# Products of layers 0 to 2 cut into four column tiles of 32 outputs, and fp32 instead of three fp32r terms in two layers

## The chip, the cores and the metric

The kernel runs on one core of a Trainium2 chip. The metric is the device time of one execution in microseconds (us); differences of a few per cent are read from several executions. Profiles are of one execution. The kernel's engines are TensorE (PE, with PEld for the loading of its weights), VectorE (DVE), ScalarE (ACT), GpSimd (POOL) and the queue of SyncE (SP), which issues transfers.

## The reference

Eight sequences of 128 steps and 128 channels (x), a condition of 8 x 128 and one low-rank factor go through four residual layers, each `x = x + ffn(cond(x))`. All is in float32.

```
# layer 0
c = (silu(x @ w1) * (x @ w3) @ w2 + routed(gelu experts, top 2 of 8)) / 3
x = x + sum over top 2 of 8 experts of  square(relu(c @ w1e)) @ w2e
# layer 1: a recurrence over 128 steps, then top 2 of 8 experts
z = sigmoid(x_t @ W_z + h @ U_z + cond @ C_z + b_z)
r = sigmoid(x_t @ W_r + h @ U_r + cond @ C_r + b_r)
h = (1 - z) * h + z * tanh(x_t @ W + (r * h) @ U + cond @ C + b)
x = x + sum_e weight_e * (gelu(h @ W1[e] + b1[e]) @ W2[e] + b2[e])
# layer 2: y = gelu(x @ W.T + low rank + bias), then top 2 of 8 experts as in layer 1
# layer 3: h_t = tanh(x_t @ Wx + b + h_{t-1} @ Wh), then three routings over 12 matrices
```

The inner width of layer 1's and layer 2's experts is 512, and all eight experts are computed for all tokens and weighed afterwards. Which experts a token takes depends on sums near ties, so the products that lead to a routing are kept at float32 accuracy.

## The kernel before

The 1,024 tokens are cut into four chunks of 32 steps (CT = 32, N = 256 tokens in a chunk, P = 128). The program writes out by hand a list of units, UNITS. A unit is a part of one layer for one chunk: stream "C" and "F" are the two halves of layer 0, "A" is layer 1's experts and "B" is layer 2's. Every engine walks through the same list in slots. In slot n TensorE does the up products of unit n (`project`) and the down products of unit n - 2 (`down`), and beside them the steps of a recurrence: those of layer 1 (`gru_gates_of` with two products and `gru_cand_of` with one, one step in a slot from layer 1 on) and, in the last third, those of layer 3 (`rnn_step`, one product each, two steps in a slot). Layer 3's experts follow at the end (`l3`), with the rest of its recurrence between them.

All of TensorE's products go through `mm`, which issues one matmul with the whole width of 128 outputs; a float32 product shows in the trace as two weight loads and two MATMULs. Three kinds matter here:

- plain float32: the downs of all layers, layer 0's ups, the recurrences, the scores. Moving columns are 256 for ups and for the downs of layers 1 and 2, 128 for layer 0's downs, 8 for a step of a recurrence.
- `mm3`, three products of the rounded type fp32r (`F32R`), one load and one MATMUL each: the ups of layers 1 and 2, and layer 3's. Weights and inputs are split beforehand into a high and a low part: high x high, low x high, high x low.
- single fp32r products, where the operands are exact in that type (`sel_pair` with `pair_w`, and the bias of layers 1 and 2).

For `mm3` the up weights of layers 1 and 2 land in `l1_up_raw` and `l2_up_raw`. ScalarE copies each of the 16 expert blocks to the high part (`up_high`, in the slots UP_HI_SLOTS), and GpSimd (layer 1) or VectorE (layer 2, `up_low`) subtracts it for the low part. `split_l1` and `layer_sums` split the input in the same way. TensorE waits for `up_split` before an expert of the first chunk. Results of ups lie in the PSUM banks U, of downs in Y, of the recurrences in ZR and HH, of small products in M. `transpose_tiles` turns layer 0's sums with TensorE.

Of the kernel before, what the change touches and what calls it, by code (L numbers as in the profile page):

```python
# [11 lines left out]
P = 128  # L12
B, T, D = 8, 128, 128
CT = 32
# [11 lines left out]
RSQRT2 = 0.5 ** 0.5  # L26

# [35 lines left out]
UP_HI_SLOTS = [8, 9] + [14 + e for e in range(E - 2)], [A_START + 4 + 2 * e for e in range(E)]  # L63
# [133 lines left out]
def adaln_ffn_program(nc, a, out):  # L197
    with ExitStack() as ctx:
# [57 lines left out]
        l1_x, l2_x = parts("l1_x", [P, N]), parts("l2_x", [P, N])  # L256
# [23 lines left out]
        with ExitStack() as layers:  # L280
            with ExitStack() as raw:
                l2_up_raw = sb("l2_up_raw", [P, E, F], scope=raw)
            l2_up_lo = sb("l2_up_lo", [P, E, F], F32R, scope=layers)
            l2_dn = sb("l2_dn", [P, E, Q, D], scope=layers)
# [6 lines left out]
        with ExitStack() as layers:  # L291
            with ExitStack() as raw:
                l1_up_raw = sb("l1_up_raw", [P, E, F], scope=raw)
            l1_up_lo = sb("l1_up_lo", [P, E, F], F32R, scope=layers)
            l1_dn_first = sb("l1_dn_first", [P, E // 2, Q, D], scope=layers)
            l1_up_hi = sb("l1_up_hi", [P, E, F], F32R, scope=layers)
            l1_dn_last = sb("l1_dn_last", [P, E // 2, Q, D], scope=layers)
# [28 lines left out]
        l2_up_hi = sb("l2_up_hi", [P, E, F], F32R)  # L326
# [7 lines left out]
        up = (l1_up_hi, l1_up_lo), (l2_up_hi, l2_up_lo)  # L334
# [94 lines left out]
        up_hi, up_split = sem("up_hi"), (sem("l1_up_split"), sem("l2_up_split"))  # L429
# [80 lines left out]
        def _(sp):  # L510
# [12 lines left out]
            sp.dma_start(l1_up_raw[:, :, :], a["L1_ffn_W1"].rearrange("e d f -> d e f")).then_inc(ld_up[0], 16)  # L523
# [6 lines left out]
            sp.dma_start(l2_up_raw[:, :, :], a["L2_ffn_w1"].rearrange("e d f -> d e f")).then_inc(ld_up[1], 16)  # L530
# [80 lines left out]
        def _(pool):  # L611
# [126 lines left out]
        def _(sc):  # L738
# [100 lines left out]
            def up_high(n):  # L839
                for l in range(2):  # L840
                    if n not in UP_HI_SLOTS[l]:
                        continue
                    e = UP_HI_SLOTS[l].index(n)
                    if e == 0:
                        sc.wait_ge(ld_up[l], 16)
                        if l == 1:
                            sc.wait_ge(y_full, DOWNS.index(AT["C", 5, CHUNKS - 1]) + 1)
                    nc.scalar.activation(up[l][0][:, e, :], (l1_up_raw, l2_up_raw)[l][:, e, :], ACT.Copy).then_inc(up_hi, 1)

# [18 lines left out]
            for n in range(A_START):  # L868
                for quarter in range(4):
# [30 lines left out]
                    if quarter == 3:  # L900
                        up_high(n)
            for n in range(A_START, SLOTS):
# [14 lines left out]
                up_high(n)  # L917
# [45 lines left out]
        def _(dve):  # L963
# [99 lines left out]
            def split_l1(step):  # L1063
# [8 lines left out]
                own(v.tensor_copy(l1_x[0][:, cols], src))  # L1072
                tt(l1_x[1][:, cols], src, l1_x[0][:, cols], ALU.subtract).then_inc(l1_split, 1)
# [157 lines left out]
            def up_low(n):  # L1231

                if n - 1 in UP_HI_SLOTS[1]:
                    e = UP_HI_SLOTS[1].index(n - 1)
                    dve.wait_ge(up_hi, E + e + 1)
                    tt(l2_up_lo[:, e, :], l2_up_raw[:, e, :], l2_up_hi[:, e, :], ALU.subtract).then_inc(up_split[1], 1)

# [104 lines left out]
            def layer_sums(n):  # L1342
# [143 lines left out]
            for n in range(A_START):  # L1486
                for quarter in range(4):
# [20 lines left out]
                    if quarter == 3:  # L1508
                        up_low(n)
            for n in range(A_START, SLOTS):  # L1510
# [21 lines left out]
                up_low(n)  # L1532
# [62 lines left out]
        def _(pe):  # L1595
            def mm(out, lhsT, rhs, start=True, stop=True, shared=False):
                return nc.tensor.matmul(out, lhsT, rhs, start=start, stop=stop, skip_group_check=shared)  # L1597

            def mm3(out, lhsT, rhs, first, last, shared=False):
# [37 lines left out]
            def router_c():  # L1637
                pe.wait_ge(ld_first, 16 * FIRST)
                pe.wait_ge(consts, 4)
                mm(M[0][:, 0:B], cond[:, :], ident[0:B, 0:B])  # L1640
                mm(M[0][:, B:B + 3 * E + 1], ones_row[:, 0:P], rows[:, :])
                mm(M[0][:, 64:64 + E], l0f_rw_in[:, :], ident[0:E, 0:E]).then_inc(m_full, 1)
# [4 lines left out]
                for i in range(T * B // P):  # L1647
                    mm(M[1][:, at(i * E, P)], xT[:, i * P:(i + 1) * P], rows_again[0])
                pe.wait_ge(set_up, 1)
                last = mm(M[1][:, at(T * B // P * E, P)], cond_tok[:, :], rows_again[1])  # L1650
# [6 lines left out]
            def later_set_up():  # L1657
                pe.wait_ge(ld_small, 16 * SMALL)
                m = bank("mid", 0)
                nc.tensor.transpose(m[:, 0:P], l2_v[:, :], ident[:, :])  # L1660
                nc.tensor.transpose(m[:, P:2 * P], l2_w_in[:, :], ident[:, :]).then_inc(m_full, 1)
                m = bank("mid", 1)
                pe.wait_ge(set_up, 2)
                mm(m[0:40, 0:3 * D], cond_tok[:, 0:40], gru_c[:, :]).then_inc(m_full, 1)

            def address_set_up():
                m = bank("mid", 2)
                mm(m[:, 0:2 * E * Q], b1_in[:, :], ident[0:2 * E * Q, 0:2 * E * Q])
                mm(m[0:DA, 256:256 + NR3 * E3], l3_u_in[:, :], ident[0:NR3 * E3, 0:NR3 * E3]).then_inc(m_full, 1)


            def score_set_up():
                pe.wait_ge(m_free, m_of("mid", 2) + 1)
                m = bank("mid", 3)
                mm(m[:, 0:NR3 * E3], l3_p_in[:, :], l3_uT[:, :]).then_inc(m_full, 1)
# [25 lines left out]
            def rnn_inputs(c):  # L1701
# [3 lines left out]
                mm(ZR[:, 0:N], rnn_w[:, 0, :], x3[:, at(c * N, N)], True, False, True)  # L1705

            def rnn_step(step):
                if step:
                    pe.wait_ge(rnn_h, step)
                mm(ZR[:, at(step % CT * B, B)], rnn_w[:, 1, :], h3[:, at(step * B, B)], False, False, True).then_inc(rnn_pre, 1)  # L1710
# [11 lines left out]
            def project(n, halves=(0, 1)):  # L1722
# [5 lines left out]
                for h in halves:  # L1728
                    u = U[n % 2][:, h * N:(h + 1) * N]
                    if stream in "AB":  # L1730
                        cols = at((2 * i + h) % Q * P, P)
                        last = mm3(u, [w[:, i // 2, cols] for w in up[stream == "B"]],
                                   [x[:, :] for x in (l1_x, l2_x)[stream == "B"]], True, True)
                    elif stream == "F":
                        last = mm(u, l0f_up[:, at((2 * i + h) * P, P)], c0[k % 2][:, :])
                    else:
                        w = l0_w13[:, i, h * P:(h + 1) * P] if i < 2 else l0_up[:, 2 * (i - 2) + h, :]
                        last = mm(u, w, xT[:, k * N:(k + 1) * N])
# [3 lines left out]
            def project_waits(n):  # L1742
# [15 lines left out]
                if stream in "AB" and k == 0 and i % 2 == 0:  # L1758
# [259 lines left out]
```

## Time and profile before

| | |
|---|---|
| times of the runs | 597.16, 599.69, 599.95 us |
| median | 599.69 us |
| span of the profiled execution | 597.6 us |
| TensorE busy | 586.4 us, 98% |
| row of weight loads busy | 540.9 us, 91% |
| VectorE, ScalarE, GpSimd busy | 336.0, 287.3, 137.6 us |

The span is from the first to the last instruction of the profiled execution; the page gives no other time of that execution. Busy times of TensorE overlap, since loads run beside MATMULs and the recorded end of a MATMUL is modelled: what a product takes is read from the distances between starts.

### The profile page before, as it was taken

To read this page: it belongs to the slowest core of one execution; us is meant where nothing else is said; L and a number is where in the kernel's file an instruction comes from. 1 tells how busy PE (TensorE), PEld (TensorE's weight loads), DVE (VectorE), ACT (ScalarE), POOL (GpSimd) and SP (SyncE) were. 2 spreads that over 40 slices of the span, in tenths; PEclk is the share of its full clock that TensorE was granted. 3 is DMA by queue.
4 is the path that set the end of the run, shared out by engine and by line. 5 is a ranking of instruction groups with operands and counts; after the bars stand their busy time and mean duration, and the time that the engine had idled before them with its cause. 6 is when DMAs were issued, how large, how long until landed. Compare 5 with 4: busy or idle time off the path is not lost.

```text
span 597.6 us, 11463 instructions
## 1 busy us (share of the span) xinstructions
PE 586.4 (98%) x4002; PEld 540.9 (91%) x4002; DVE 336.0 (56%) x1070; ACT 287.3 (48%) x955; POOL 137.6 (23%) x468
## 2 busy tenths in 40 slices
PE   8989999999999999999999999999999999999997
PEld 8779888899999999999999999989999899898996
DVE  3784645764554354454644555379795763775414
ACT  2466655655655455555555566666733323312210
POOL 3236233212222222222222220000211321312410
PEclk9999999999999999999999999999999999999999
DMA  9999900002001111001020021380503002002000
GB/s 251 310 318 130 79 5 1 2 2 72 1 1 32 43 36 38 1 5 68 5 69 2 0 73 69 75 141 2 177 1 107 6 6 108 4 6 106 10 0 10
DMA packets 55315, 35.45 MB, mean 59 GB/s; under 512 B 29993, under 2 KB 48985, under 8 KB 54745
## 3 DMA queue, kind: packets, MB, share of 16 engines
q1 hardware_dynamic: 52848, 33.93, 24.1%
q10 hardware_dynamic: 2408, 0.78, 0.7%
q8 instruction: 32, 0.52, 0.4%
q14 instruction: 27, 0.21, 0.1%
HBM read 34.06 MB, written 0.64 MB: 58 GB/s over the span
## 4 chain that ended last, share of the span: by engine, by line
PE 88%; DVE 7%; issue 2%; ACT 2%; POOL 1%; DVEq 0%; POOLq 0%
PE Y L1597 36%; PE U L1597 33%; PE ZR L1597 8%; PE HH L1597 8%; PE M L1597 3%; DVE acc_a L976 2%; DVE cmp_a L968 0%; ACT L816 0%; PE M L1613 0%; DVE rh L976 0%; DVE h L1077 0%; ACT cand_keep L781 0%; DVE acc_b L976 0%; DVE l_x_lo L968 0%; DVE h_gru L1060 0%
## 5 line engine op out<-in xcount | busy, mean ns | idle before, releaser
L803 ACT ACTIVATE gated<-U,b1T 128x256 f32<-128x256 f32 x256 | 106.7, 472 | 0.0
L1597 PE MATMUL U<-l_x_hi,l_up_hi 128*128 128x256 f32 x256 | 83.4, 326 | 0.0
L1060 DVE TENSOR_TENSOR_SCAN h_gru<-blend,cand_keep 128x16 f32<-128x16 f32 x128 | 25.2, 197 | 96.4 <-ACT cand_keep L781 83.5
L685 POOL TENSOR_SCALAR blend<-zr_s 128x8 f32<-128x8 f32 x128 | 26.5, 207 | 216.7 <-ACT zr_s L777 216.7
L785 ACT ACTIVATE h<-ZR,rnn_b 128x8 f32<-128x8 f32 x128 | 34.3, 268 | 78.5 <-PE ZR L1597 76.9
L1597 PE MATMUL U<-l_x_lo,l_up_hi 128*128 128x256 f32 x256 | 72.0, 281 | 0.0
L1597 PE MATMUL U<-l_x_hi,l_up_lo 128*128 128x256 f32 x256 | 71.6, 280 | 0.0
L1597 PE MATMUL Y<-gated,l_dn 128*128 128x256 f32 x256 | 69.6, 396 | 0.0
L781 ACT ACTIVATE cand_keep<-HH 128x8 f32<-128x8 f32 x128 | 22.9, 179 | 91.9 <-PE HH L1597 91.7
L1597 PE MATMUL U<-scaled_hi,l_up_hi 128*128 128x256 f32 x192 | 57.5, 299 | 0.0
L1597 PE MATMUL U<-scaled_lo,l_up_hi 128*128 128x256 f32 x192 | 54.2, 282 | 0.0
L1597 PE MATMUL U<-scaled_hi,l_up_lo 128*128 128x256 f32 x192 | 54.1, 282 | 0.0
L1597 PEld LDWEIGHTS HH<-h_gru,gru_u 128*128 128x128 f32 x256 | 46.5, 190 | 6.6 <-DVE h_gru L1060 1.0
L1597 PEld LDWEIGHTS ZR<-h,rnn_w 128*128 128x128 f32 x256 | 43.3, 189 | 6.9 <-ACT h L785 2.5
L1597 PEld LDWEIGHTS U<-l_x_hi,l_up_lo 128*128 128x128 f32 x256 | 48.7, 190 | 0.1
L1597 PEld LDWEIGHTS U<-l_x_hi,l_up_hi 128*128 128x128 f32 x256 | 48.6, 190 | 0.1
L1597 PEld LDWEIGHTS U<-l_x_lo,l_up_hi 128*128 128x128 f32 x256 | 48.1, 188 | 0.0
L976 DVE SCALAR_TENSOR_TENSOR acc_a<-Y,mix,acc_a 128x128 f32<-128x128 f32 x96 | 33.7, 351 | 24.7 <-PE Y L1597 22.0
L1597 PEld LDWEIGHTS Y<-gated,l_dn 128*128 128x128 f32 x256 | 44.0, 191 | 3.8 <-issue 0.2
L1597 PEld LDWEIGHTS HH<-rh,gru_u 128*128 128x128 f32 x256 | 39.1, 188 | 9.1 <-DVE rh L976 7.5
L1597 PE MATMUL ZR<-h_gru,gru_u 128*128 128x8 f32 x256 | 47.1, 256 | 0.0
L1597 PE MATMUL HH<-rh,gru_u 128*128 128x8 f32 x256 | 39.5, 227 | 2.0 <-DVE rh L976 1.5
(280 smaller groups left out, 1363.0 us busy)
## 6 DMA issues: line engine op xcount, KB each, us to landing
l_bc<-dw SPq DMA_DIRECT2D x4, 1536.0 KB, 6.3
stage<-L_ffn_W_dram SPq DMA_DIRECT2D x4, 768.0 KB, 15.4
w_raw<-L_ffn_W_dram SPq DMA_DIRECT2D x12, 256.0 KB, 5.5
l_bc<-dmix SPq DMA_DIRECT2D x9, 256.0 KB, 3.8
l_bc<-dmix SPq DMA_DIRECT2D x3, 768.0 KB, 5.2
l_up_raw<-L_ffn_W_dram SPq DMA_DIRECT2D x1, 2048.0 KB, 11.7
l_up_raw<-L_ffn_w_dram SPq DMA_DIRECT2D x1, 2048.0 KB, 13.4
l_weighted<-dmix SPq DMA_DIRECT2D x3, 512.0 KB, 4.7
```

What stands on the lines that cost most here:

```text
L685: nc.gpsimd.tensor_scalar(z_part, zr_s[:, 0, :], 0.5, 0.5, ALU.mult, ALU.add)
L781: nc.scalar.activation(cand, HH[:, at(N + step % CT * B, B)], ACT.Tanh).then_inc(gru_cand, 1)
L785: nc.scalar.activation(h3[:, at((step + 1) * B, B)], ZR[:, at(step % CT * B, B)], ACT.Tanh, bias=rnn_b[:, 0:1]).then_inc(rnn_h, 1)
L803: last = nc.scalar.activation(gated[:, n % 4, h * N:(h + 1) * N], U[n % 2][:, h * N:(h + 1) * N], ACT.Gelu, bias=b1T[:, col:col + 1])
L976: return v.scalar_tensor_tensor(out=out, in0=in0, scalar=scalar, in1=in1, op0=op0, op1=op1)
L1060: v.tensor_tensor_scan(out=h_gru[:, at(step % CT * 2 * B, 2 * B)], data0=blend[:, :], data1=cand_keep[:, :], initial=0.0, op0=ALU.mult, op ...
L1597: return nc.tensor.matmul(out, lhsT, rhs, start=start, stop=stop, skip_group_check=shared)
```

## The change

A new function `tmm` takes the place of `mm` in everything that TensorE does before layer 3's experts, the turning of x at the start left out. It cuts the weights into pieces of 32 columns and issues one matmul for each, into the 32 PSUM partitions that belong to it, all with the same moving operand. The ups of layers 1 and 2 become one plain float32 product instead of three of fp32r, so the splits of weights and inputs go, with their slots and semaphores; TensorE now waits once for each layer's up weights to land. The single fp32r products are read as float32. Memory keeps its places (`l1_spare`, `l2_spare`). In layer 3's experts nothing changes: `rnn_inputs`, `rnn_step` and `l3_scores` get the product to use as an argument, `tmm` before and `mm` there.

```diff
+TILE_M = 32
...
-UP_HI_SLOTS = [8, 9] + [14 + e for e in range(E - 2)], [A_START + 4 + 2 * e for e in range(E)]
...
-        l1_x, l2_x = parts("l1_x", [P, N]), parts("l2_x", [P, N])
+        l1_x, l2_x = sb("l1_x", [P, N]), sb("l2_x", [P, N])
...
-            sp.dma_start(l1_up_raw[:, :, :], a["L1_ffn_W1"].rearrange("e d f -> d e f")).then_inc(ld_up[0], 16)
+            sp.dma_start(l1_up[:, :, :], a["L1_ffn_W1"].rearrange("e d f -> d e f")).then_inc(ld_up[0], 16)
...
-            for e in range(E):
-                pool.wait_ge(up_hi, e + 1)
-                if e:
-                    pool.wait_ge(up_split[0], e)
-                nc.gpsimd.tensor_tensor(out=l1_up_lo[:, e, :], in0=l1_up_raw[:, e, :], in1=l1_up_hi[:, e, :],
-                                        op=ALU.subtract).then_inc(up_split[0], 1)
-            pool.wait_ge(up_split[0], E)
...
-                    nc.scalar.activation(up[l][0][:, e, :], (l1_up_raw, l2_up_raw)[l][:, e, :], ACT.Copy).then_inc(up_hi, 1)
...
-                own(v.tensor_copy(l1_x[0][:, cols], src))
-                tt(l1_x[1][:, cols], src, l1_x[0][:, cols], ALU.subtract).then_inc(l1_split, 1)
+                v.tensor_copy(l1_x[:, cols], src).then_inc(l1_split, 1)
...
-                    tt(l2_up_lo[:, e, :], l2_up_raw[:, e, :], l2_up_hi[:, e, :], ALU.subtract).then_inc(up_split[1], 1)
...
-                    own(v.tensor_copy(l2_x[0][:, :], l2_in[:, :]))
-                    tt(l2_x[1][:, :], l2_in[:, :], l2_x[0][:, :], ALU.subtract).then_inc(m_free, 1)
+                    v.tensor_copy(l2_x[:, :], l2_in[:, :]).then_inc(m_free, 1)
...
+            def tmm(out, lhsT, rhs, start=True, stop=True, shared=False):
+
+                cols = lhsT.shape[-1]
+                for col in range(0, cols, TILE_M):
+                    part = at(col, min(TILE_M, cols - col))
+                    last = mm(out[part, :], lhsT[:, part], rhs, start, stop, shared)
+                return last
...
-                    last = nc.tensor.transpose(bank[:, i * P:(i + 1) * P], acc[:, i, :], ident[:, :])
+                    last = tmm(bank[:, i * P:(i + 1) * P], acc[:, i, :], ident[:, :])
...
-                    mm(bank, pair_w[:, g * D:(g + 1) * D], sel_pair[:, :], g != 2, False, True)
-                    mm(bank, gru_w[:, g, :], x1[:, at(chunk * N, N)], False, False, True)
+                    tmm(bank, pair_w[:, g * D:(g + 1) * D].bitcast(F32), sel_pair[:, :].bitcast(F32), g != 2, False, True)
+                    tmm(bank, gru_w[:, g, :], x1[:, at(chunk * N, N)], False, False, True)
...
-                    mm((ZR, HH)[g][:, at(step % CT * B, B)], gru_u[:, g, :], h, False, False, True).then_inc(gru_zr, 1)
+                    tmm((ZR, HH)[g][:, at(step % CT * B, B)], gru_u[:, g, :], h, False, False, True).then_inc(gru_zr, 1)
...
-                mm(HH[:, at(N + step % CT * B, B)], gru_u[:, 2, :], rh[:, :], False, False, True).then_inc(gru_hh, 1)
+                tmm(HH[:, at(N + step % CT * B, B)], gru_u[:, 2, :], rh[:, :], False, False, True).then_inc(gru_hh, 1)
...
-                        last = mm3(u, [w[:, i // 2, cols] for w in up[stream == "B"]],
-                                   [x[:, :] for x in (l1_x, l2_x)[stream == "B"]], True, True)
+                        last = tmm(u, up[stream == "B"][:, i // 2, cols], (l1_x, l2_x)[stream == "B"][:, :])
                     elif stream == "F":
-                        last = mm(u, l0f_up[:, at((2 * i + h) * P, P)], c0[k % 2][:, :])
+                        last = tmm(u, l0f_up[:, at((2 * i + h) * P, P)], c0[k % 2][:, :])
...
-                if stream in "AB" and k == 0 and i % 2 == 0:
-                    pe.wait_ge(up_split[stream == "B"], i // 2 + 1)
+                if stream in "AB" and (i, k) == (0, 0):
+                    pe.wait_ge(ld_up[stream == "B"], 16)
...
-                    last = mm(Y[j % 2][:, cols], w[:, q, :], gated[:, n % 4, at(h * N, N)], q == 0, q == Q - 1)
+                    last = tmm(Y[j % 2][:, cols], w[:, q, :], gated[:, n % 4, at(h * N, N)], q == 0, q == Q - 1)
...
-                        mm(m[:, 0:N], b2[l][:, :], (combT_a, combT_b)[l][:, :]).then_inc(m_full, 1)
+                        tmm(m[:, 0:N], b2[l][:, :].bitcast(F32), (combT_a, combT_b)[l][:, :].bitcast(F32)).then_inc(m_full, 1)
...
-            for c in range(2):
-                rnn_inputs(c + 2)
-                l3(c, lambda s, c=c: rnn_step((c + 2) * CT + s), True)
+            for c in range(2):
+                rnn_inputs(c + 2, mm)
+                l3(c, lambda s, c=c: rnn_step((c + 2) * CT + s, mm), True)
```

Every other `mm` of layers 0 to 2 (layer 0's downs, the scores, the small products of set-up, layer 2's inner products, the fillers of Y) becomes `tmm` in the same way.

## Rows read from the trace of the kernel before

**Rows 1.** The page's busy times: engine, busy us (share of the span), instructions.
```profile
PE 586.4 (98%) x4002; PEld 540.9 (91%) x4002; DVE 336.0 (56%) x1070; ACT 287.3 (48%) x955; POOL 137.6 (23%) x468
```

**Rows 2.** TensorE's waits: line waited for, us in total, times, longest.
```profile
PE HH L1597 <- POOL ident L614: 1.6, 1, 1.6
...
PE M L1597 <- DVE l_x_lo L968: 0.6, 1, 0.6
```

**Rows 3.** Busy times by stage: layer 0, layers 1 and 2, layer 3.
```profile
8.15:126.70 118.55, 114.52 (x781) 101.37 (x780) 73.65 (x285) 65.77 (x187) 37.14 (x121) 1.00 0.66 125
126.70:436.80 310.10, 308.76 (x2142) 290.51 (x2142) 170.18 (x584) 182.28 (x664) 59.50 (x294) 1.00 0.16 44
436.80:597.60 160.80, 156.53 (x1052) 142.73 (x1050) 91.56 (x202) 37.76 (x102) 35.33 (x27) 1.00 0.10 34
```

**Rows 4.** Timeline of TensorE in layer 0: start, us until the last end, records merged.
```profile
19.00 1.05 PE L1597 MATMUL Y<-l_dn,gated 128*128 128x128 f32 x8
19.89 1.03 PE L1597 MATMUL U<-h,l_up 128*128 128x256 f32 x4
20.76 1.05 PE L1597 MATMUL Y<-l_dn,gated 128*128 128x128 f32 x8
```

**Rows 5.** Timeline of TensorE in layer 3, 48 MATMULs from first to last.
```profile
527.25 0.28 PE L1597 MATMUL U<-scaled_hi,l_up_hi 128*128 128x256 f32 x1
...
533.00 0.28 PE L1597 MATMUL U<-scaled_hi,l_up_hi 128*128 128x256 f32 x1
```

**Rows 6.** Timeline of TensorE, one slot of layer 1.
```profile
161.50 0.28 PE L1597 MATMUL HH<-h_gru,gru_u 128*128 128x8 f32 x2
...
161.86 0.36 PE L1597 MATMUL U<-l_x_hi,l_up_hi 128*128 128x256 f32 x1
...
162.66 0.28 PE L1597 MATMUL HH<-rh,gru_u 128*128 128x8 f32 x2
162.79 1.11 PE L1597 MATMUL Y<-gated,l_dn_last 128*128 128x256 f32 x4
163.74 0.28 PE L1597 MATMUL HH<-h_gru,gru_u 128*128 128x8 f32 x2
```

**Rows 7.** Timeline of the weight loads in the same slot.
```profile
161.61 0.30 PEld L1597 LDWEIGHTS ZR<-h_gru,gru_u 128*128 128x128 f32 x2
161.83 0.19 PEld L1597 LDWEIGHTS U<-l_x_hi,l_up_hi 128*128 128x128 f32 x1
```

**Rows 8.** ScalarE by line and form: xcount, busy us, mean ns, idle before.
```profile
L848 ACT ACTIVATE l_up_hi<-l_up_raw 128x512 fp32r<-128x512 f32 x16 | 9.9, 626 | 0.0
```

**Rows 9.** The tile l_up_raw: the issue of layer 2's transfer, and the landings.
```profile
L530 SPq DMA_DIRECT2D l_up_raw<-L_ffn_w_dram x1: 3454/3454/3454, 25.3 to 25.3; - x1
...
DMA to landing us min/median/max: 11.7/12.6/13.4
```

**Rows 10.** Weight loads around a product of 40 outputs: timeline, and by form.
```profile
25.50 0.15 PEld L1597 LDWEIGHTS M<-gru_c,cond_tok 128*40 128x40 f32 x2 [0.17 <-issue]
26.27 0.51 PEld L1597 LDWEIGHTS U<-h,l_up 128*128 128x128 f32 x3 [0.62 <-DVE silu L976]
...
L1597 PEld LDWEIGHTS M<-gru_c,cond_tok 128*40 128x40 f32 x2 | 0.2, 114 | 0.2 <-issue 0.2
```

**Rows 11.** TensorE by form until 436.8 us: xcount, busy us, mean ns.
```profile
L1597 PE MATMUL U<-l_x_hi,l_up_hi 128*128 128x256 f32 x256 | 83.4, 326 | 0.0
...
L1597 PE MATMUL Y<-gated,l_dn 128*128 128x256 f32 x256 | 69.6, 396 | 0.0
L1597 PE MATMUL ZR<-h_gru,gru_u 128*128 128x8 f32 x256 | 47.1, 256 | 0.0
...
L1597 PE MATMUL Y<-l0f_dn,gated 128*128 128x128 f32 x192 | 28.3, 284 | 1.1 <-DVE acc_a L976 1.1
...
L1597 PE MATMUL HH<-sel_pair,pair_w 128*128 128x256 f32 x8 | 3.7, 467 | 0.0
```

More of the change, by code:

```diff
@@ L280, in adaln_ffn_program @@
         with ExitStack() as layers:
-            with ExitStack() as raw:
-                l2_up_raw = sb("l2_up_raw", [P, E, F], scope=raw)
-            l2_up_lo = sb("l2_up_lo", [P, E, F], F32R, scope=layers)
+            l2_up = sb("l2_up", [P, E, F], scope=layers)
             l2_dn = sb("l2_dn", [P, E, Q, D], scope=layers)
@@ L291, in adaln_ffn_program @@
         with ExitStack() as layers:
-            with ExitStack() as raw:
-                l1_up_raw = sb("l1_up_raw", [P, E, F], scope=raw)
-            l1_up_lo = sb("l1_up_lo", [P, E, F], F32R, scope=layers)
+            l1_up = sb("l1_up", [P, E, F], scope=layers)
             l1_dn_first = sb("l1_dn_first", [P, E // 2, Q, D], scope=layers)
-            l1_up_hi = sb("l1_up_hi", [P, E, F], F32R, scope=layers)
+            sb("l1_spare", [P, E, F], scope=layers)
             l1_dn_last = sb("l1_dn_last", [P, E // 2, Q, D], scope=layers)
@@ L899, in _ @@
                         table_of(ACT.Gelu)
-                    if quarter == 3:
-                        up_high(n)
             for n in range(A_START, SLOTS):
@@ L1639, in router_c @@
                 pe.wait_ge(consts, 4)
-                mm(M[0][:, 0:B], cond[:, :], ident[0:B, 0:B])
-                mm(M[0][:, B:B + 3 * E + 1], ones_row[:, 0:P], rows[:, :])
-                mm(M[0][:, 64:64 + E], l0f_rw_in[:, :], ident[0:E, 0:E]).then_inc(m_full, 1)
+                tmm(M[0][:, 0:B], cond[:, :], ident[0:B, 0:B])
+                tmm(M[0][:, B:B + 3 * E + 1], ones_row[:, 0:P], rows[:, :])
+                tmm(M[0][:, 64:64 + E], l0f_rw_in[:, :], ident[0:E, 0:E]).then_inc(m_full, 1)
                 pe.wait_ge(x_rest, 2)
@@ L1647, in router_c @@
                 for i in range(T * B // P):
-                    mm(M[1][:, at(i * E, P)], xT[:, i * P:(i + 1) * P], rows_again[0])
+                    tmm(M[1][:, at(i * E, P)], xT[:, i * P:(i + 1) * P], rows_again[0])
                 pe.wait_ge(set_up, 1)
-                last = mm(M[1][:, at(T * B // P * E, P)], cond_tok[:, :], rows_again[1])
+                last = tmm(M[1][:, at(T * B // P * E, P)], cond_tok[:, :], rows_again[1])
                 last.then_inc(m_full, 1)
@@ L1731, in project @@
                         cols = at((2 * i + h) % Q * P, P)
[L1732 to L1733 removed]
+                        last = tmm(u, up[stream == "B"][:, i // 2, cols], (l1_x, l2_x)[stream == "B"][:, :])
                     elif stream == "F":
[L1735 removed]
+                        last = tmm(u, l0f_up[:, at((2 * i + h) * P, P)], c0[k % 2][:, :])
                     else:
                         w = l0_w13[:, i, h * P:(h + 1) * P] if i < 2 else l0_up[:, 2 * (i - 2) + h, :]
[L1738 removed]
+                        last = tmm(u, w, xT[:, k * N:(k + 1) * N])
                 if 1 in halves:
@@ L1784, in fill_y @@
                 pe.wait_ge(y_free, j - 1)
-                mm(Y[j % 2][:, 0:P], ident[:, :], ident[:, :])
+                tmm(Y[j % 2][:, 0:P], ident[:, :], ident[:, :])
             def down(n, halves=(0, 1)):
@@ L1807, in down @@
                         if stream == "C" and i == 1:
-                            last = mm(y[:, t * D:(t + 1) * D], hid, l0_w2[:, h, :], h == 0, h == 1)
+                            last = tmm(y[:, t * D:(t + 1) * D], hid, l0_w2[:, h, :], h == 0, h == 1)
                         elif stream == "C":
-                            last = mm(y[:, (2 * t + h) * D:(2 * t + h + 1) * D], hid, l0_dn[:, 2 * (i - 2) + h, :])
+                            last = tmm(y[:, (2 * t + h) * D:(2 * t + h + 1) * D], hid, l0_dn[:, 2 * (i - 2) + h, :])
                         elif i < 2:
-                            last = mm(y[:, (2 * t + h) * D:(2 * t + h + 1) * D], hid, l0f_dn[:, 2 * i + h, :])
+                            last = tmm(y[:, (2 * t + h) * D:(2 * t + h + 1) * D], hid, l0f_dn[:, 2 * i + h, :])
                         else:
-                            last = mm(y[:, t * D:(t + 1) * D], hid, l0f_dn[:, 2 * i + h, :], h == 0, h == 1)
+                            last = tmm(y[:, t * D:(t + 1) * D], hid, l0f_dn[:, 2 * i + h, :], h == 0, h == 1)
                 if 1 in halves:
@@ L1829, in logits @@
                 for t, xt in enumerate(tiles(x)):
-                    last = mm(m[:, t * E:(t + 1) * E], xt, gate_w[:, int(stream == "B"), :])
+                    last = tmm(m[:, t * E:(t + 1) * E], xt, gate_w[:, int(stream == "B"), :])
                 last.then_inc(m_full, 1)
@@ L1846, in sums_l0 @@
                     for t, x in enumerate(tiles(c0[k % 2])):
-                        last = mm(m[:, t * E:(t + 1) * E], x, l0f_rw[:, :])
+                        last = tmm(m[:, t * E:(t + 1) * E], x, l0f_rw[:, :])
                     last.then_inc(m_full, 1)
@@ L1867, in l2_pre @@
                     pe.wait_ge(z_scaled, k + 1)
-                    mm(bank_of("zp", k)[:, 0:N], l2_uT[:, :], z1m[:, :], False, True, True).then_inc(pre_full, 1)
+                    tmm(bank_of("zp", k)[:, 0:N], l2_uT[:, :], z1m[:, :], False, True, True).then_inc(pre_full, 1)
             def l2_inner(n):
@@ L1874, in l2_inner, with l3_scores @@
                     m, x = bank("zp", k), x1[:, at(k * N, N)]
-                    mm(m[:, 0:N], pair_w[:, 3 * D:], sel_pair[:, :], True, False, True)
+                    tmm(m[:, 0:N], pair_w[:, 3 * D:].bitcast(F32), sel_pair[:, :].bitcast(F32), True, False, True)
                     pe.wait_ge(summed[0], k + 1)
-                    mm(m[:, 0:N], l2_wT[:, :], x, False, False, True)
-                    mm(m[:, N:], l2_v[:, :], x, False, True, True).then_inc(m_full, 1)
+                    tmm(m[:, 0:N], l2_wT[:, :], x, False, False, True)
+                    tmm(m[:, N:], l2_v[:, :], x, False, True, True).then_inc(m_full, 1)
             def idle(*_):
                 pass
-            def l3_scores(c, idx, bank):
+            def l3_scores(c, idx, bank, product):
                 pe.wait_ge(l3_ready, 2 * c + 1)
@@ L1887, in l3_scores @@
                 for i in range(TILES):
-                    last = mm(bank[:, i * NR3 * E3:(i + 1) * NR3 * E3], l3_in[:, i * P:(i + 1) * P], l3_sT[:, :])
+                    last = product(bank[:, i * NR3 * E3:(i + 1) * NR3 * E3], l3_in[:, i * P:(i + 1) * P], l3_sT[:, :])
                 last.then_inc(m_full, 1)
@@ L1892, in l3_first @@
                 if n == L3_SCORE:
-                    l3_scores(0, m_of("score", 0), bank_of("score", 0))
+                    l3_scores(0, m_of("score", 0), bank_of("score", 0), tmm)
             for n in range(A_START):
@@ L1927, in _ @@
                     if step % CT == 0:
-                        rnn_inputs(step // CT)
-                    rnn_step(step)
+                        rnn_inputs(step // CT, tmm)
+                    rnn_step(step, tmm)
                 sums_l0(n)
@@ L1934, in _ @@
                 for step in rnn[1:]:
-                    rnn_step(step)
+                    rnn_step(step, tmm)
                 l2_inner(n)
```

46 lines of the change are left out of this document (14 added, 32 removed).

## Prediction

> **What bounds the kernel now.** I read the page's busy times first [rows 1]: TensorE is busy for 586.4 of the span's 597.6 us, and the row of its weight loads for 540.9. The table of TensorE's waits [rows 2] says that this is real: eight rows, 6.9 us together, so it starves for about 1%. The table by stage [rows 3] gives 118.6 us for layer 0, 310.1 for layers 1 and 2 and 160.8 for layer 3, all at the full clock, and TensorE fills each. So the end is a sum of TensorE's prices, and the question is the price of a product before and after. Recorded durations (0.19 a load, 0.28 to 0.4 a MATMUL) overlap and are no prices; I take the distance between starts.
>
> The timeline of TensorE in layer 0 [rows 4] gives two. A plain fp32 product is two records, one for each half of its weights. Four records of 256 columns last from 19.89 to 20.76: 0.217 each, **0.434 a product**. Eight of 128 columns last from 19.00 to 19.89: 0.111 each, **0.222 a product**. In layer 3, 48 fp32r MATMULs start between 527.25 and 533.00 [rows 5]: 0.12 each, so three terms cost **0.36**.
>
> A slot of layer 1 [rows 6] is 2.24 long: two ups of three terms, two downs of 0.434 and three recurrence products of 8 columns. 2.24 - 0.72 - 0.87 leaves 0.65, **0.22 a recurrence product**, though 8 columns are next to nothing to stream. The loads say why [rows 7]: two loads begin at 161.61 and the next at 161.83, 0.11 each. A long product hides its loads behind 0.217 of streaming; a recurrence product is its two loads.
>
> **What is removed.** Sixteen ScalarE copies of 0.626 [rows 8] and the subtractions on GpSimd and VectorE behind them, and the split of each layer's input. TensorE is fed by other work meanwhile: its only row that names a split is 0.6 us [rows 2]. I count 0 and keep -0.6. The new wait on the up weights is not met late: layer 2's weights are issued at 25.3 and land within 13.4 [rows 9], and layer 1 starts at about 126.8, the border of [rows 3]. Behind it on TensorE's queue would stand the whole stage, so this cover matters, but it is some 88 us thick.
>
> **What is added.** Each product becomes four, of 32 outputs, each in two passes: eight loads and eight MATMULs for two and two. Each MATMUL still streams all 256 columns, so a quarter of the outputs takes as long. Four tiles side by side would therefore give no more than before; everything hangs on how much of them overlaps. No row of this kernel shows two column tiles at once, so the price lies between two ends.
>
> *All four overlap:* 256 columns cost 0.434 as now, 128 columns 0.222. *None overlap:* eight times 0.217 = 1.74, and 0.89.
>
> I take the middle, for a reason in the order. `tmm` issues first tile, first half; first tile, second half; second tile, first half; and so on. The rows show TensorE starting MATMULs one at a time in that order: the second pass of a product begins 0.217 after the first although its load needs only 0.11 [rows 4, 7]. The second half of a tile uses the same 32 columns as the first, so it waits until that has streamed, and what is behind it in the queue waits too. Then only the second half of one tile and the first half of the next run together: one streaming time for each tile, four for a product. **256 columns: 4 x 0.217 = 0.868. 128 columns: 0.444.**
>
> The Trainium skill (TensorE: Matmul & The Clock Gate, Part 3, "What overlaps and what doesn't") says that tiles' MATMULs run concurrently with some 4 ns between starts but start and end strictly in program order; the trace agrees as to the order, no run here shows the concurrency, and by that rule the sum is this middle one.
>
> For products of 8 columns the loads set the price. Two loads of 40 columns last 0.15 together where one lasts 0.114 [rows 10], so the second begins 0.036 after the first: the distance goes with the columns (0.036 for 40, 0.11 for 128), hence an estimate of 0.028 for 32. One after another, eight are 0.22: **no change**. The ends: 0.056 if the four tiles load side by side, 0.22 if not.
>
> Other modes of the array cost little. The 40-output product at 25.50 is followed by a load that begins only at 26.27 [rows 10]; two passes of 384 columns at 0.217/256 are 0.65, so some 0.1 passes with the array empty, and the load is bare (the row names VectorE's silu, so less may be the mode's). That is at most 0.2 a change of mode, now met a few times at the ends of the stages: 1 us, kept out of the sum.
>
> **The sum**, from the counts of records in the stretch before layer 3 [rows 11], two records a product:
> - 758 records of 256 columns in fp32 (13 rows; layer 2's downs are the first), 379 products: + 379 x 0.434 = +164.5
> - 256 ups of layers 1 and 2, three terms to four tiles: 256 x (0.868 - 0.36) = +130
> - 24 single fp32r products that become fp32: 24 x (0.868 - 0.12) = +18
> - 382 records of 128 columns, 191 products: 191 x 0.222 = +42.4
> - 18 transposes by the array, one pass of about 0.11, to 0.444: +6
> - some 480 products of few columns (recurrences, scores): 0
>
> Together +361 on a span of 597.6: 958.6. The runs are 597.2 to 599.95 with median 599.69, 2.1 over this span, and the page gives the profiled execution no other time, so I forecast **960 us**. Layer 3 keeps its 160.8.
>
> Its own range: 880 if the small products fall to 0.056 all the same (480 x 0.164 = -79), 1010 if each of 635 long products loses the 0.08 that the downs lose now behind a recurrence product (162.79 to 163.74 is 0.95 for 0.87, [rows 6]).
>
> **The rivals.**
> *The tiles run free, and short loads overlap (faster).* If each tile has a queue of its own, the second half of tile one holds up nobody, and long products keep 0.434. The ups still lose, 256 x 0.074 = +19, the singles +8, the transposes +2: +29. Recurrences gain up to 0.164 on 480 products, -79. Sum -50, **550 us** at the far end. It decides where a small product falls below 0.16. For it: recurrences are weight loads and nothing else [rows 7], and loads get shorter with columns [rows 10]. Against it: the order of starts [rows 4, 7]. The skill (TensorEngine Tiling (Array Packing), Key Properties) says that tiles operate independently and load and multiply in parallel; this would be that outcome if it holds across both halves of one product, which no run here shows.
>
> *The tiles run free, but loads take turns.* Then only the +29 is left, **629 us**, or anything down to 600 with some loads hidden. For it: eight loads of 0.028 are two of 0.11.
>
> *Nothing overlaps*, because a product of 32 outputs holds the array as one of 128 does, so that the change doesn't do what it says: 379 x 1.3 + 256 x 1.38 + 24 x 1.62 + 191 x 0.67 + 18 x 0.78 = +1027, **1630 us**. For it: the 40-output product streams its 384 columns no faster than a full one [rows 10].
>
> That TensorE stops being the bound has no chance here: other engines had slack [rows 1] and lose work.
>
> **How the numbers follow.** The forecast has 0.53: it follows from the order of starts, which every row shows, but the same-tile wait is inferred. The free tiles with short loads have 0.27, those without 0.15, no overlap 0.05. A measurement of this kernel tells 0.5%, 3 us, from no change. Faster needs the first rival with a small product under about 0.15: 0.26; the band between takes 0.05 from the edge of the first two rivals; slower 0.69. The range goes from 565 to 1010: it leaves out the deepest gain (about 0.06), the forecast's upper tail (0.06) and no overlap (0.05). The likeliest case alone is 880 to 1010.
>
> **What would show it.** In a slot of layer 1: length 2.24 to about 4.1, with an up of eight MATMULs at 0.87 and a down at 0.87; starts in pairs, close together and then some 0.217 apart. Layer 0's downs of four products go from 0.89 to about 1.78. Recurrence products stay near 0.22 of TensorE. Layer 3's f32r distance of 0.12 stays. I am wrong if an fp32 product of 256 columns starts anew every 0.43: then the wait inside a tile isn't there, and the small products alone decide the sign.

## The result, and the profile after

The changed kernel takes **582.73 us** (median of 4 runs, 581.77 to 588.03) where the kernel before takes 599.69: a ratio of 0.9746, 95% interval 0.9698 to 0.9793, so 2.5% faster. The forecast was 960 with a range of 565 to 1010. The time lies in the range, but the likeliest case was wrong in its direction: what came is the first rival, in which the tiles run free, with about a third of the gain that it gave as its far end (550).

The profiled execution took 581.77, its span is 580.0. First the page's busy times of the changed kernel (its helper `mm` is now L1559), then TensorE's waits, then the busy times by stage, as in [rows 1 to 3]:

```profile
PE 549.9 (95%) x11868; PEld 405.8 (70%) x11868; DVE 326.9 (56%) x1050; ACT 268.9 (46%) x939; POOL 128.7 (22%) x460
```
```profile
PE Y L1559 <- issue: 8.9, 5, 2.3
PE HH L1559 <- DVE rh L950: 7.6, 19, 0.7
PE ZR L1559 <- issue: 3.5, 2, 2.2
PE U L1559 <- issue: 1.7, 1, 1.7
...
PE M L1559 <- issue: 0.5, 1, 0.5
```
```profile
6.61:129.97 123.36, 105.56 (x3169) 75.99 (x3169) 71.78 (x281) 58.91 (x178) 27.56 (x115) 0.99 0.61 127
129.97:419.74 289.77, 282.91 (x7631) 182.35 (x7623) 163.13 (x567) 170.77 (x658) 60.99 (x294) 0.99 0.18 49
419.74:580.00 160.26, 156.38 (x1052) 142.72 (x1050) 91.38 (x202) 37.71 (x102) 35.13 (x27) 1.00 0.10 34
```

The matmul records have tripled (4002 to 11868), and yet the weight loads are busy for a quarter less. By stage, against [rows 3]: layer 0, counted from its first up, takes 4.8 us more, layers 1 and 2 together 20.3 less, layer 3 0.5 less. The first up comes at 6.61 here and at 8.15 before, because TensorE's first products run at about half their later pace for a while, longer in some executions than in others: eight products `HH<-ident` just ahead of it take 1.16 here, 2.08 before, and 2.08 also in run 1 below, whose program is the same up to layer 1. So one or two us of layer 0 can differ between executions with no edit behind them. Waits that were hardly there in [rows 2] have appeared: "issue" (TensorE waits for nothing that the profile shows) and the GRU's reset product rh.

A slot of layer 1, TensorE's timeline as in [rows 6]:

```profile
159.09 0.22 PE L1559 MATMUL HH<-h_gru,gru_u 128*32 128x8 f32 x8
159.15 0.23 PE L1559 MATMUL ZR<-h_gru,gru_u 128*32 128x8 f32 x8
159.22 1.05 PE L1559 MATMUL U<-l_x,l_up 128*32 128x256 f32 x16
160.08 0.22 PE L1559 MATMUL HH<-rh,gru_u 128*32 128x8 f32 x8
160.14 1.05 PE L1559 MATMUL Y<-gated,l_dn_last 128*32 128x256 f32 x16
161.01 0.23 PE L1559 MATMUL HH<-h_gru,gru_u 128*32 128x8 f32 x8
```

From one HH<-h_gru to the next the slot is 1.92, where it was 2.24. The two downs are 16 MATMULs, and the next product starts 0.87 after them (160.14 to 161.01): 0.435 each, what one full-width product cost. Sixteen streams of 256 columns in the time of four, so four run at once. The busy times of the tile Y in the first two quarters of that stretch (the stretch, then TensorE, its loads and VectorE, with the number of records in it) say how they start:

```profile
160.14:160.36 0.22, 0.22 (x4) 0.14 (x8) 0.00 (x0) 1.00 0.00 0
160.36:160.57 0.21, 0.21 (x8) 0.13 (x4) 0.00 (x0) 1.00 0.00 0
```

Four MATMULs start in the first 0.22 and four more in the next, while the first four are still on record: one for each tile, if the passes of a tile follow each other. A recurrence product is eight MATMULs, and its successor starts 0.06 later (159.09, 159.15, 159.22); before it was 0.22. Both the named sign of being wrong (a new fp32 product every 0.43) and the rival's far end for a small product (0.056) are here.

In layer 0 the timeline of TensorE shows where the issue waits stand (the first and the last are shown); behind it the busy times between the first five of them (the second figure is the stretch, then each engine's busy time and count):

```profile
16.64 0.52 PE L1559 MATMUL Y<-l_w,gated 128*32 128x128 f32 x10 [1.66 <-issue]
...
70.51 0.64 PE L1559 MATMUL Y<-l_dn,gated 128*32 128x128 f32 x16 [2.33 <-issue]
```
```profile
16.64:22.97 6.33, 5.06 (x127) 4.42 (x127) 4.57 (x19) 1.79 (x3) 2.73 (x4) 1.00 1.06 365
22.97:33.96 10.99, 9.36 (x252) 7.14 (x252) 8.02 (x25) 3.85 (x9) 3.53 (x6) 1.00 1.05 292
33.96:40.55 6.59, 4.88 (x127) 3.57 (x126) 5.36 (x21) 3.25 (x7) 0.00 (x0) 1.00 1.05 352
40.55:47.53 6.98, 4.76 (x126) 3.78 (x127) 2.41 (x8) 4.96 (x7) 0.00 (x0) 1.00 1.26 229
```

The waits are 126 to 127 MATMULs apart, or twice that; with the loads that is 253 records. The last two columns say that the DMA engines are full meanwhile (a mean busy share over 1). The queue that brings instructions, in two stretches of the changed kernel, 8 to 72 us and 75 to 360 us (packets, MB, share of 16 engines):

```profile
q1 hardware_dynamic: 33986, 14.49, 109.9%
...
q8 instruction: 11, 0.18, 1.5%
```
```profile
q1 hardware_dynamic: 7470, 8.08, 9.9%
q8 instruction: 63, 1.03, 1.4%
```

In the first stretch 11 packets of 16 KB come in among 14.5 MB of data, and seven issue waits are met; in the second 63 packets come in, with the data queue at a tenth, and not one is. Of the two waits on ZR, behind layer 0, the longer one, which ends at 382.83, falls where DMA traffic is full once more (a mean share of 1.10, in the busy times below). The other, 1.3 us that end at 364.83, comes behind such a stretch: the share is 1.19 until 361 and 0.02 from 363 on, so this one is not explained by full engines alone.

```profile
380.00:382.00 2.00, 0.60 (x12) 0.12 (x4) 1.95 (x3) 0.00 (x0) 0.00 (x0) 1.00 1.10 184
```

So the reading: one packet carries some 250 instructions, and TensorE waits for it mostly where the weights fill the DMA engines. The Trainium skill (Advanced Engine Details and Errata, "ISA Cache") has a cache line of 16 KB for 256 instructions; the counts above agree.

### The profile page after: what moved, and what is told of

Its sections match the earlier page's. It is cut to its first block, busy times and chain, and to the rows that moved or that the text cites. A ratio compares the mean times of both kernels' runs of the same rounds, so it can differ in the third digit from the quotient of the medians.

```text
span 580.0 us, 27122 instructions
## 1 busy us (share of the span) xinstructions
PE 549.9 (95%) x11868; PEld 405.8 (70%) x11868; DVE 326.9 (56%) x1050; ACT 268.9 (46%) x939; POOL 128.7 (22%) x460
## 4 chain that ended last, share of the span: by engine, by line
PE 78%; DVE 9%; issue 5%; DMA 3%; ACT 2%; SPq 1%; POOL 1%; DVEq 0%; POOLq 0%
PE Y L1559 32%; PE U L1559 32%; PE HH L1559 5%; PE ZR L1559 4%; PE M L1559 4%; DVE acc_a L950 2%; DMA l_bc<-dw 2%; DMA l_dn<-L_cond_W2e_dram 1%; DVE x L942 1%; DVE rh L950 1%; DVE cmp_a L942 1%; DVE product L942 1%; DVE h_gru L1034 0%; DVE cmp_b L942 0%; ACT cand_keep L769 0%
## 5 line engine op out<-in xcount | busy, mean ns | idle before, releaser
L1559 PE MATMUL U<-l_x,l_up 128*32 128x256 f32 x2048 | 137.4, 382 | 0.0
L1559 PEld LDWEIGHTS U<-l_x,l_up 128*32 128x32 f32 x2048 | 60.5, 112 | 19.7 <-issue 0.8
L1559 PE MATMUL Y<-gated,l_dn 128*32 128x256 f32 x1024 | 68.7, 384 | 0.4 <-DVE product L942 0.4
L1559 PEld LDWEIGHTS HH<-rh,gru_u 128*32 128x32 f32 x1024 | 27.0, 108 | 45.3 <-DVE rh L950 38.9
L1559 PE MATMUL U<-scaled_hi,l_up_hi 128*128 128x256 f32 x192 | 57.5, 299 | 0.0
L1559 PE MATMUL U<-scaled_lo,l_up_hi 128*128 128x256 f32 x192 | 54.2, 282 | 0.0
L1559 PE MATMUL U<-scaled_hi,l_up_lo 128*128 128x256 f32 x192 | 54.1, 282 | 0.0
L1559 PEld LDWEIGHTS ZR<-h,rnn_w 128*32 128x32 f32 (+1 forms) x640 | 37.9, 126 | 21.5 <-ACT h L773 6.3
L1559 PEld LDWEIGHTS HH<-h_gru,gru_u 128*32 128x32 f32 x1024 | 32.2, 108 | 20.6 <-DVE h_gru L1034 12.4
L1559 PE MATMUL Y<-l_dn_hi,hid_hi 128*128 128x512 f32 (+1 forms) x100 | 39.8, 400 | 0.2 <-DVE acc_a L950 0.2
L1559 PE MATMUL HH<-rh,gru_u 128*32 128x8 f32 x1024 | 31.6, 181 | 8.8 <-DVE rh L950 7.6
L1559 PEld LDWEIGHTS Y<-gated,l_dn 128*32 128x32 f32 x1024 | 31.3, 111 | 12.2 <-ACT gated L791 1.1
L1559 PE MATMUL Y<-l_dn_lo,hid_hi 128*128 128x512 f32 (+1 forms) x100 | 38.1, 383 | 0.0
L1559 PE MATMUL ZR<-h,rnn_w 128*32 128x8 f32 (+1 forms) x640 | 34.0, 185 | 3.9 <-issue 3.5
```

## The experiments

All times are medians against the kernel before on the same chip. Stages are taken from each run's busy times by stage.

**1. The order of the tiles.** `tile_first` issues the two ups of a slot tile by tile, and the downs likewise:

```
+    for col in range(0, P, TILE_M):
+        part = at(col, TILE_M)
+        for out, lhsT, rhs, start, stop in products:
+            last = mm(out[part, :], lhsT[:, part], rhs, start, stop)
```

> The changed kernel (582.7 us), but in layers 1 and 2 the two ups of a slot are issued together tile by tile (tile 1 of the first product, tile 1 of the second, tile 2 of the first, ...), and the two downs likewise: same work, same tiles, another order. Theory 'a queue for each tile': tiles do not wait for each other, so two ups still take 0.87 and a slot stays near 1.92; total 578 to 592. Rival 'one queue': TensorE starts MATMULs in the order of the program, and the changed kernel is fast only because four different tiles follow each other in it; then tile 1 of the second product waits for tile 1 of the first, everything behind waits too, two products take five times 0.434 instead of two: 2.17 for 0.87, on 256 pairs +333, total about 915.

590.35 us (589.67 to 591.03, two runs), ratio 0.9864 (0.9826 to 0.9903). The rival of one queue, at about 915, is 325 us off and falls. Its timeline of TensorE in a slot of layer 1:

```profile
160.36 0.21 PE L1559 MATMUL HH<-rh,gru_u 128*32 128x8 f32 x3
160.42 0.38 PE L1559 MATMUL Y<-gated,l_dn_last 128*32 128x256 f32 x1
160.42 0.18 PE L1559 MATMUL HH<-rh,gru_u 128*32 128x8 f32 x2
160.45 0.38 PE L1559 MATMUL Y<-gated,l_dn_last 128*32 128x256 f32 x1
160.45 0.18 PE L1559 MATMUL HH<-rh,gru_u 128*32 128x8 f32 x2
160.48 0.38 PE L1559 MATMUL Y<-gated,l_dn_last 128*32 128x256 f32 x1
160.49 0.18 PE L1559 MATMUL HH<-rh,gru_u 128*32 128x8 f32 x1
```

All of HH<-rh is ahead of Y in the program, yet Y's first MATMUL starts at 160.42 and HH<-rh's last at 160.49. A tile goes on to the next product while another is still at the one before. The profiled execution is 9.3 us longer than that of the changed kernel. Layers 1 and 2, the only stage that the edit touches, take 5.3 of it (295.1 for 289.8); the tiles start 0.033 apart in this order, so that a slot probably ends later by what the last tile is behind. The rest is a later start of layer 1 (133.9 for 130.0), from the later first up (8.29) and longer issue waits, and not the order's. The Trainium skill's rule that starts follow the program strictly (TensorE: Matmul & The Clock Gate, Part 3), which the prediction set beside its order of starts, is not what this run shows; its other rule (TensorEngine Tiling (Array Packing), Key Properties), that tiles work independently, is.

**2. Two tiles of 64.** `tiles_64`: `TILE_M = 64`.

> The changed kernel with two tiles of 64 outputs in place of four of 32. Theory 'loads side by side, their length goes with the columns': a recurrence product costs about 0.11 (two passes of 0.056) where four tiles take about 0.06; 0.05 on some 480 small products is +24, less half of the 14.6 us of issue waits because half the instructions are fetched: about 600. Rival 'tiles' loads run side by side at a length of their own': a small product keeps its price, only the issue waits fall: 575. Long products keep 0.434 in both.

580.56 us (578.58 to 582.04), 0.9709 (0.9672 to 0.9746). My theory missed, at about 600; the rival's 575 is nearer. The recurrence product in it, with its successor:

```profile
160.70 0.24 PE L1559 MATMUL HH<-rh,gru_u 128*64 128x8 f32 x4
160.78 1.07 PE L1559 MATMUL Y<-l0f_dn,gated 128*64 128x128 f32 x16
```

It costs 0.08, not 0.11: the price of a load doesn't double with its columns. And no issue wait is left in this run. By stage, layer 0 is 9.8 us shorter than in the changed kernel, and layers 1 and 2 are 6.0 longer (350 small products at 0.02 more would be 7):

```profile
7.25:120.80 113.55, 106.34 (x1589) 81.46 (x1590) 72.05 (x281) 59.23 (x179) 26.96 (x113) 1.00 0.66 134
120.80:416.57 295.77, 294.14 (x3816) 205.44 (x3813) 162.72 (x567) 173.84 (x658) 60.65 (x294) 1.00 0.18 47
```

**3. Full width until the first GRU step.** `late_tiles`:

```
 def tmm(out, lhsT, rhs, ...):
+    if not tiled[0]:
+        return mm(out, lhsT, rhs, start, stop, shared)
...
 if gates is not None:
+    tiled[0] = True
     gru_gates_of(gates)
```

> The changed kernel, but TensorE's products before the first GRU step (about 60 us into the span) at full width; tiles from there on. Theory 'instruction fetch': the issue waits of layer 0 (1.7, 1.3, 1.4, 1.7 and 2.2 us at 16.6, 23.0, 34.0, 40.6 and 47.5) come from four times the instructions fetched while the weights land; they go, and the halved clock at 60 with them: first GRU step near 55 as in the kernel before, total 575 to 577. Rival 'the weights set the pace there': what waited for instructions then waits for data; first GRU step stays near 60, total 582.

575.76 us (574.03 to 578.15), 0.9623 (0.9588 to 0.9659), as the theory of instruction fetch has it. The first GRU product comes at 52.9 (59.6 in the changed kernel, 54.2 before; the 55 named ahead of this run is a candidate product, 0.9 later). The two longest of the issue waits that are left, 6.6 us in all where the changed kernel has 14.6:

```profile
PE Y L1559 <- issue: 4.0, 1, 4.0
PE HH L1559 <- issue: 1.6, 1, 1.6
```

Both come behind the first tiles; the waits have moved to where four times the instructions meet the rest of the weights.

**4. Ups at full width.** `ups_full`: `last = mm(u, ...)` in place of `tmm` for the ups of layers 1 and 2.

> The changed kernel, but the ups of layers 1 and 2 as full-width plain fp32 products between tiled ones: same streaming (0.434 each), two changes between full width and tiles a slot, 512 fewer... that is 1,536 fewer MATMULs. Theory 'a change of tiling is cheap': at most 0.02 each, total 580 to 588. Rival 'a change drains the array': 0.1 to 0.2 each, 256 of them, +26 to +51: 609 to 634.

610.05 us (607.14 to 612.29), 1.0191 (1.0150 to 1.0232): 27.3 us over the changed kernel for 256 changes of tiling, 0.107 each. By stage it is 23.9 in layers 1 and 2 (313.7 for 289.8), 0.093 each. The rival is right, at its low end. Its timeline:

```profile
161.61 0.22 PE L1559 MATMUL HH<-h_gru,gru_u 128*32 128x8 f32 x8
161.67 0.23 PE L1559 MATMUL ZR<-h_gru,gru_u 128*32 128x8 f32 x8
161.83 0.70 PE L1559 MATMUL U<-l_x,l_up 128*128 128x256 f32 x2
```

Between tiles HH<-h_gru hands over after 0.06; from ZR to the full-width U it takes 0.16. The Trainium skill (TensorEngine Tiling (Array Packing), Key Properties, first point) says that a change of tiling mode drains the array; this agrees with it, at a price of about 0.1 here.

**5. No tiles.** `no_tiles`: `TILE_M = 128`, so the change is left with plain fp32 and without splits.

> The changed kernel with a tile size of 128: every product at full width again, in plain fp32, no splits; so the change without its tiles. Theory 'the forecast's terms': ups +19 (256 times 0.074), singles +8, transposes +2, removed splits -0.6 on 599: 627. Rival 'the splits' removal is worth more than 0.6, because ScalarE's and VectorE's work on them stood in the way of layer 0' (the kernel whose early part ran at full width reached the first GRU step at 52.9, the kernel before at 55.05): 2 less, and the singles cost less than thought: 618 to 623.

620.40 us (618.95 to 621.66), 1.0366 (1.0330 to 1.0403). That is in the rival's band, though its reason of the splits isn't borne out (see the removed splits below). Layer 0, then layers 1 and 2:

```profile
6.82:126.60 119.78, 116.75 (x802) 104.16 (x801) 72.62 (x283) 61.78 (x179) 27.16 (x114) 1.00 0.63 127
126.60:457.07 330.47, 330.36 (x1908) 299.38 (x1908) 162.81 (x567) 179.43 (x656) 59.76 (x294) 1.00 0.15 41
```

Against [rows 3], layers 1 and 2 take 20.4 more (the ups, forecast at 19, and some singles), layer 0 1.2 more. The tiles alone are therefore worth 620.4 - 582.7 = 37.7.

**6. Recurrences alone in tiles.** `small_only`: the kernel before, with `tmm` for the products of `gru_gates_of`, `gru_cand_of` and, ahead of layer 3, `rnn_step`.

> The kernel before, with only the recurrences' products of 8 columns in four tiles; ups, downs and all else as before. Four changes of tiling a slot in layers 1 and 2, two a GRU product in layer 0. Theory 'every change of tiling costs about 0.1' (the run with full-width ups: 27 us for 256 changes): 128 slots by 4 by 0.1 = +51, layer 0 another +13, and the small products give back 51 (352 of them from 0.172 to 0.081, downs 7, layer 0 12): 612. Rival 'a change hides under the load that a small product waits for anyway': the price falls away on most of them: 550 to 570.

617.31 us (617.08 to 619.24), 1.0322 (1.0290 to 1.0355), 5 over the theory and far from the rival: the changes of tiling cost more than the small products give. Layers 1 and 2 take 329.3 for 310.1.

**7. All but the ups in tiles.** `ups_f32r`: the kernel before, every product of layers 0 to 2 in `tmm` except `mm3` of the ups.

> The kernel before with all products of layers 0 to 2 in four tiles except the ups of layers 1 and 2, which stay at full width with three fp32r terms and their splits. Theory 'prices add': the run with full-width plain ups (610), less 256 times 0.074 for three terms: 591, plus 2 for the splits: 593. Rival 'the change between fp32r at full width and fp32 in tiles costs more than that between plain products': above 600.

597.16 us (594.18 to 599.82 over 10 runs), 0.9971 (0.9944 to 0.9997). That is 4 over the theory, and the median is not over 600. Its layers 1 and 2 take 301.4, 12.3 less than with plain full-width ups (313.7; forecast -19). Of the 6.7 that are missing, 4.8 are waits for rh and for the split input l_x_lo (5.4 us, where run 4 waits 0.6 for rh). Its layer 0 takes 127.8, 4.4 more than in the changed kernel: the granted clock falls to its half (1.2 GHz) twice there and not once (the mean is 0.97), which is 1.7 or so, and the issue waits are 12.7 for 11.1.

**8. Two tiles in layer 0, four behind it.** `two_then_four`:

```
+tile_m = [64]
-    for col in range(0, cols, TILE_M):
+    for col in range(0, cols, tile_m[0]):
...
 for n in range(A_START, SLOTS):
+    tile_m[0] = TILE_M
```

> The changed kernel with two tiles of 64 in layer 0 and four of 32 from layer 1 on. Theory 'fetch in layer 0, columns behind it': layer 0 as with two tiles everywhere (layer 1's ups start at 120.8), layers 1 and 2 as in the changed kernel (289), layer 3 as ever (160): span 570, total 571 to 574, faster than all so far. Rival 'layers 1 and 2 only look shorter with four tiles because they start later there, behind the weights': the stage takes 295 also here, total 577 to 580.

574.55 us (573.18 to 576.36), 0.9593 (0.9557 to 0.9629): **the fastest here**, 8.2 us under the changed kernel and level with `late_tiles`. It is half a us over the theory's 571 to 574, and layers 1 and 2 take 291.5, not the rival's 295. By stage:

```profile
8.29:122.84 114.55, 107.31 (x1630) 81.52 (x1630) 72.06 (x281) 59.15 (x178) 27.07 (x113) 1.00 0.68 130
122.84:414.32 291.48, 281.68 (x7631) 185.43 (x7623) 163.31 (x567) 171.13 (x658) 61.65 (x294) 1.00 0.19 49
```

**9. The candidate product later.** `cand_late`, on top of run 8:

```
 for h in range(2):
+    if h:
+        between()          # the slot's gru_cand_of
     q = 2 * (i % 2) + h
     last = tmm(Y[j % 2][:, cols], ...)
```

> The kernel with two tiles in layer 0 and four behind it (574.6 us), but in layers 1 and 2 the candidate product of a GRU step stands between the two downs of its slot instead of ahead of them: same work on TensorE. Theory 'the recurrence is now almost as long as the slot': in a slot of 1.92 of the changed kernel, gates to candidate takes 0.79 at the least and candidate to the next gates 0.87, so 0.25 is left; 0.43 later makes the next gates late by about 0.2 in 96 slots: +15 to +25, total 590 to 600. Rival 'TensorE's own work alone sets the slot': nothing is late, and the waits for the GRU's reset product fall away: 568 to 575.

593.52 us (590.72 to 594.54), 0.9925 (0.9896 to 0.9955): 19 us over run 8, as the theory of the recurrence says. Its timeline in layer 1:

```profile
160.71 0.22 PE L1559 MATMUL HH<-rh,gru_u 128*32 128x8 f32 x8
160.77 0.62 PE L1559 MATMUL Y<-gated,l_dn_last 128*32 128x256 f32 x8
161.49 0.25 PE L1559 MATMUL HH<-h_gru,gru_u 128*32 128x8 f32 x8
```

One down behind the candidate should be over 0.434 later, at 161.20; the gates start at 161.49, 0.78 behind the candidate. In the changed kernel the same chain, ScalarE and VectorE between TensorE's products, reads, behind the candidate product at 160.08:

```profile
160.43 0.18 ACT L769 ACTIVATE cand_keep<-HH 128x8 f32<-128x8 f32 x1 [0.72 <-PE HH L1559]
...
160.64 0.19 DVE L1034 TENSOR_TENSOR_SCAN h_gru<-blend,cand_keep 128x16 f32<-128x16 f32 x1 [0.77 <-ACT cand_keep L769]
```

h_gru ends at 160.83, and the next gates start at 161.01.

**10. Tiles of two sizes in one slot.** `long_64`, on top of run 8: `size = tile_m[0] if rhs.shape[-1] == B else 64`.

> The kernel with two tiles in layer 0 and four behind it (574.6 us), but behind layer 0 only products of 8 columns take four tiles of 32; the long ones (ups, downs, transposes) take two of 64, so the size of the tiles changes up to four times a slot. Theory 'only the change between full width and tiles costs': half the long instructions, small products stay at 0.08: 571 to 575. Rival 'every change of the tile's size costs about 0.1': 128 slots by 4 by 0.1 = +51: about 620.

621.84 us (621.77 to 622.06), 1.0408 (1.0387 to 1.0428). The rival is right: a change between tile sizes costs what one between full width and tiles does. Its layers 1 and 2 take 339.2, 47.7 more than in run 8, over 512 changes 0.093 each:

```profile
160.62 0.25 PE L1559 MATMUL HH<-h_gru,gru_u 128*32 128x8 f32 x8
160.71 0.23 PE L1559 MATMUL ZR<-h_gru,gru_u 128*32 128x8 f32 x8
160.87 1.08 PE L1559 MATMUL U<-z1m_c,l0f_up 128*64 128x256 f32 x8
```

## Why the prediction was wrong, point by point

**The bound** was read rightly: TensorE's prices set the end. "That TensorE stops being the bound has no chance here" still holds by the page (95% busy), but by little: from gates to candidate and back the recurrence takes about 1.6 of the slot's 1.92 (0.79, as set out ahead of run 9, and the 0.78 of its timeline, where the text ahead of it has 0.87), and run 9 shows that 0.43 more on it costs 19 us.

**The step that failed** is "The second half of a tile uses the same 32 columns as the first, so it waits until that has streamed, and what is behind it in the queue waits too". The first half of the sentence holds as far as the rows go: the fours of MATMULs start 0.217 apart. The second doesn't: the changed kernel starts four at once, run 1 shows tiles that run past each other, and a product of 256 columns costs 0.435, where the forecast had 0.868. The order of starts in [rows 4, 7] could not tell: at full width the array is one tile, and every MATMUL is behind the same one. Of the +361, +165 for long fp32 products, +42 for those of 128 columns and most of +130 for the ups hung on this one inference.

**Ups, singles, transposes** in the rival: +29 in the forecast; run 5 has +21 in the runs, +20.4 of it in layers 1 and 2. That fits the ups' +19, which no run takes by itself, and leaves little of the 10 for the singles and transposes.

**Removed splits** at -0.6: run 5, which has no splits, takes 45.6 from its first up (6.82) to the first GRU product (52.40), the kernel before 46.0 (8.15 to 54.17). The 0.4 between them is less than layer 0's start differs by from execution to execution. So no gain is shown beyond the -0.6; the text ahead of run 5 set a first product (52.9) against a candidate (55.05).

**Small products.** "No change" was wrong, and the rival's far end right in the slot: 0.06. The reason given for it, that a load's length goes with its columns, is not: 64 outputs cost 0.08 in run 2. What makes 0.22 into 0.06 is not settled beyond that: tiles side by side, at a price that does not go in proportion to their width.

**Where the rival's gain went.** It gave the small products -79, and the tiles measured -37.7.
- In layers 1 and 2 the forecast's price makes 350 products by 0.164 = -57; run 5 against the changed kernel gives 330.5 - 289.8 = -40.7. Of the 17 between, 3.5 are issue waits and 2.2 waits for rh; nearly two more are the clock, below. Some 9 I did not trace to single rows.
- In layer 0 the 98 recurrence products should have given -16, and the stage is 3.6 longer than in run 5: 11.1 issue waits and 5.4 waits for rh (of 7.6), and again nearly two of the clock, which leaves some 1.5 open. Run 2 takes the issue waits away, with half the instructions, and run 3 about half of them, with full width for the first part; their layer 0 is 9.8 and 4.3 us shorter.

**A change of mode** was put at up to 0.2 and kept out of the sum as met a few times. That was right for this change, which avoids the price by putting everything in tiles of one size: runs 4 and 10 measure it at 0.09 to 0.11, and run 6 is slower than the kernel before by it.

## What to carry to other kernels

Column tiles of TensorE run past each other, so a product cut into four costs what it did where the stream sets its price, and a quarter or so where the weight load does. Put a whole stage into tiles of one size: each change of size costs some 0.1 us, and the four changes of a slot cost more here than its three small products gained (run 6). Four times the instructions cost next to nothing in this kernel while the DMA engines are not full; where weights still land, full width or larger tiles made layer 0 shorter (runs 2, 3 and 8).

## What the hardware showed that I had not expected

A wait for instructions can cost twice: TensorE stands still, and then it runs at a lower clock. Behind the waits of 2.2 us that end at 47.53 and 382.83 the granted clock falls to its half (1.2 GHz), in the busy times of the changed kernel:

```profile
49.00:51.00 2.00, 2.00 (x38) 1.90 (x34) 0.07 (x1) 0.60 (x1) 0.00 (x0) 0.50 1.11 103
...
384.00:386.00 2.00, 2.00 (x48) 1.16 (x43) 1.91 (x2) 1.06 (x4) 0.00 (x0) 0.50 0.04 8
```

Before, the clock was full over all three stages [rows 3]. Two such dips of some 3.4 us at half the clock are in this execution (mean clock 0.994), about 1.7 us each. The text ahead of run 3 puts the first of them at 60; it is at 49 to 52. Not every such wait is followed by one: behind the wait of 2.3 that ends at 70.51 the clock stays full, and the run with two tiles in layer 0 has no dip in its stages above (1.00), though it waits 2.2 for issue once behind layer 0. What decides is open.

And a product of 8 columns costs nearly the same in two tiles of 64 (0.08) as in four of 32 (0.06), where the full array takes 0.22: the price does not go in proportion to the width of the load.
